# Turning the z and y rows of an attention stage by transposing transfers instead of matmuls

**Trace summary.** The page is one execution under the profiler, slowest core; times in us unless marked ns, Lnnn a source line. Parts: engine busy times, 40 slices in busy tenths (PEclk is TensorE's granted clock), DMA queues, the critical chain, the costliest instruction groups (busy, mean ns, idle before and its releaser), DMA issues. The chain is left out here.

```text
span 1793.5 us, 35498 instructions
## 1 busy us (share of the span) xinstructions
PE 1500.4 (84%) x10281; PEld 825.1 (46%) x10282; DVE 1258.6 (70%) x2750; ACT 829.4 (46%) x1241; POOL 1032.4 (58%) x1029
## 2 busy tenths in 40 slices
PE   5665899999999999999999999931888877677775
PEld 3321455555555555555555555520444433333332
DVE  6756777888787787878877888724667765555553
ACT  6755455555455555555555555511334433232331
POOL 0611555667666666766676666554556556666663
PEclk9877899999999999999999999965999997889888
DMA  5975122323222324222323222104444324444442
GB/s 180 234 195 183 62 80 80 136 82 121 88 79 75 125 74 135 79 79 86 123 82 113 78 79 74 63 25 148 130 136 140 123 95 134 144 143 149 140 137 73
DMA packets 116675, 201.81 MB, mean 113 GB/s; under 512 B 23699, under 2 KB 51475, under 8 KB 115848
## 3 DMA queue, kind: packets, MB, share of 16 engines
q1 hardware_dynamic: 88520, 129.99, 23.3%
q0 software_dynamic: 28096, 71.08, 12.8%
HBM read 120.75 MB, written 83.07 MB: 114 GB/s over the span
## 5 line engine op out<-in xcount | busy, mean ns | idle before, releaser
L719 PE MATMUL mix<-u_sb,pT 128*128 128x512 f16 (+1 forms) x1920 | 426.5, 380 | 15.0 <-ACT pT L822 8.2
L690 PE MATMUL scores<-m_sb,zT 128*128 (+2 forms) x2304 | 415.8, 340 | 3.4 <-ACT zT L802 3.4
L1514 PE MATMUL out_bank<-w_parts,y_columns 128*128 x1440 | 368.4, 411 | 0.0
L690 PEld LDWEIGHTS scores<-m_sb,zT 128*128 128x128 f16 x2304 | 224.3, 99 | 173.9 <-issue 4.9
L719 PEld LDWEIGHTS mix<-u_sb,pT 128*128 128x128 f16 (+1 forms) x1920 | 183.3, 98 | 229.5 <-issue 11.7
L1536 ACT COPY y_columns<-yT_bank 128x1024 f16<-128x1024 f16 x120 | 121.5, 1012 | 335.8 <-remote 164.8
L1514 PEld LDWEIGHTS out_bank<-w_parts,y_columns 128*128 128x128 f16 x1440 | 146.0, 105 | 169.4 <-issue 48.2
L1454 POOL DMA_INDIRECT got_ring<-x_mid,token x120 | 127.7, 1064 | 165.2 <-DVE token L1567 133.9
L807 ACT ACTIVATE expd<-expd 128x385 f32<-128x385 f32 (+1 forms) x192 | 104.9, 546 | 252.8 <-DVE expd L905 252.8
L1504 PE MATMUL yT_bank<-ident,y_rows_parts 128*128 128x128 f16 x960 | 78.3, 228 | 146.3 <-ACT y_rows_parts L1542 81.2
L1169 POOL TENSOR_TENSOR z_parts<-z,z_parts 128x512 f16<-128x512 f32 x64 | 89.4, 1397 | 148.1 <-ACT z_parts L795 148.1
(11 more groups left out here) (150 smaller groups left out, 2359.0 us busy)
## 6 DMA issues: line engine op xcount, KB each, us to landing
x_ln<-in_x_dram SPq DMA_DIRECT2D x64, 256.0 KB, 2.6
x_res<-in_x_dram SPq DMA_DIRECT2D x64, 256.0 KB, 2.8
x_mid<-x_out SPq DMA_DIRECT2D x64, 256.0 KB, 2.1
out_dram<-x_out SPq DMA_DIRECT2D x64, 256.0 KB, 2.4
w_raw<-in_L_ffn_expert_w_dram SPq DMA_DIRECT2D x64, 128.0 KB, 2.4
m_dram<-m_stage SPq DMA_DIRECT2D x32, 231.0 KB, 5.3
u_dram<-m_sb SPq DMA_DIRECT2D x48, 154.0 KB
m_sb<-m_dram SPq DMA_DIRECT2D x3, 2464.0 KB
```

Source lines behind the costliest of these rows:

```text
L690: last = pe.matmul(scores[k][:, 0:n], zT[:, s, zp, t, :], m, start=(t == 0 and (zp, mp) == PRODUCTS[0]), stop=(t == DT - 1 and (zp, mp) == ...
L719: last = pe.matmul(mix[:], pT[0:n, k, pp, :], u_sb[0:n, k, up, :], start=(k == 0 and (pp, up) == PRODUCTS[0]), stop=(k == KT - 1 and (pp, ...
L1514: last = pe.matmul(c.out_bank[s][:], yT[:, s, yp, t, :], w_parts[:, bass.ds(e, 1), t, wp, :].rearrange("p a n -> p (a n)"), start=(t == 0 ...
```

**Starting point.**

- time, median of 3 executions: 1794.45 us (1790.93 to 1797.47)
- profiled execution: 1795.37 us, its span 1793.5 us
- TensorE busy (PE): 1500.4 us, 84% of the span
- VectorE busy (DVE): 1258.6 us, 70%
- GpSimd busy (POOL): 1032.4 us, 58%
- ScalarE busy (ACT): 829.4 us, 46%
- DMA queue fed by the sync engine: 129.99 MB, 23.3% of 16 engines' span

**Computes.**

```
x = x + tanh(g_xattn) * attention(layernorm(x), ctx)   # its own layernorm first, 16 heads of 64, 77 keys
x = x + tanh(g_ffn) * experts(layernorm(x))

attention(x, ctx):  xn = layernorm(x) * gamma + beta;  q = xn @ w_q;  k, v = split(ctx @ w_kv)
                    out = softmax(q k^T / 8) v;  return (out @ w_out + b_out) * tanh(gate)
experts(x):         probs = softmax(x @ gate_w.T + gate_b);  weights, selected = top_k(probs, 2)
                    weights of the two null experts are dropped, the rest normalised
                    return sum over the chosen e < 8 of weight_e * (x @ expert_w[e] + expert_b[e])
```

**Patch.** In the attention stage z and y are no longer turned by TensorE into a PSUM bank and copied from there by ScalarE. The sync engine, which already issues all loads and stores of the stage, issues a transposing transfer from the rows (`z_parts`, `y_parts`) to the turned tiles (`zT`, `yT`) instead, 128 x 1024 float16 each, as soon as both parts of the rows are split and the turned tile's last reader is done. `yT` gets two buffers. The order of the sync engine's step is now: turn z of tile i+1, turn y of tile i-3, then what it did before. p is still turned on TensorE.

```diff
@@ -444,7 +444,7 @@
         x_spread = sb("x_spread", [P, 2, 1])
         y = sb("y", [P, 2, D])
         y_parts = sb("y_parts", [P, 2, 2, D], F16)
-        yT = sb("yT", [P, 2, DT, P], F16)
+        yT = sb("yT", [P, 2, 2, DT, P], F16)
         gate_raw = sb("gate_raw", [P, DT, GATES])
         gate_scaled = sb("gate_scaled", [P, DT, GATES])
         gate_parts = sb("gate_parts", [P, DT, 2, GATES], F16)
...
@@ -485,7 +485,6 @@
         pT_bank = [psum(f"pT_bank{k}", [P, 4, 2, P], F16) for k in range(3)]
         gate_bank = scores[1][:, GATE0:GATE0 + GROUP * GATES].rearrange("p (t g) -> p t g", t=GROUP)
         rank_bank = scores[1][:, RANK0:RANK0 + GROUP * TOP_K * EXPERTS].rearrange("p (t e) -> p t e", t=GROUP)
-        zT_bank = psum("zT_bank", [P, 2, DT, P], F16)
         mix = psum("mix", [P, D])
 
         affine_in = sem("affine_in")
...
@@ -597,11 +594,39 @@
                 sp.dma_start(w_raw[:, s, :], w_rows[bass.ds(i // 2, 1), s].rearrange("a p n -> (a p) n")).then_inc(
                     w_in[s], 16)
 
+            def turn_z(i, s):
+                sp.wait_ge(z_hi_ready, i + 1)
+                sp.nop(nofuse=True)
+                sp.wait_ge(z_lo_ready, i + 1)
+                sp.nop(nofuse=True)
+                if later(i, 2):
+
+                    sp.wait_ge(scores_ready, 3 * (i - 1))
+                sp.nop(nofuse=True)
+                sp.dma_start_transpose(out=zT[:, s].rearrange("p l t q -> p (l t) q"),
+                                       in_=z_parts[:, s].rearrange("p l d -> p (l d)")).then_inc(zT_in[s], 16)
+
+            def turn_y(i, s):
+                sp.wait_ge(y_hi_ready, i + 1)
+                sp.nop(nofuse=True)
+                sp.wait_ge(y_lo_ready, i + 1)
+                sp.nop(nofuse=True)
+                if later(i, 2):
+
+                    sp.wait_ge(gate_summed, i - 1)
+                sp.nop(nofuse=True)
+                sp.dma_start_transpose(out=yT[:, s].rearrange("p l t q -> p (l t) q"),
+                                       in_=y_parts[:, s].rearrange("p l d -> p (l d)")).then_inc(yT_in[s], 16)
+
             def store(i, s):
                 sp.dma_start(rows(x_mid, i), x_out[:, s, :]).then_inc(stored[s], 16)
                 sp.dma_start(rows(x_final, i), x_out[:, s, :]).then_inc(stored[s], 16)
 
-            def step(i, s, more=True, before=True):
+            def step(i, s, more=True, before=True, turns=True, turns_y=True):
+                if turns:
+                    turn_z(i + 1, 1 - s)
+                if turns_y:
+                    turn_y(i - 3, 1 - s)
                 if before:
 
                     sp.wait_ge(x_out_ready, i - 1)
...
@@ -627,13 +652,17 @@
 
 
                 i0 = b * TPB
-                step(i0, 0, before=not first)
+                step(i0, 0, before=not first, turns_y=not first)
                 if not first:
                     sp.wait_ge(mix_ready, i0)
                     for load in load_u(sp, u_sb, u_dram, b):
                         load.then_inc(u_in, 16)
-                step(i0 + 1, 1, before=not first)
-                with sp.Fori(0, TPB // 2 - 3) as q:
+                step(i0 + 1, 1, before=not first, turns_y=not first)
+                if first:
+                    step(2, 0, turns_y=False)
+                    for n in range(3, 6):
+                        step(n, n % 2)
+                with sp.Fori(2 if first else 0, TPB // 2 - 3) as q:
                     for k in range(2):
                         step(i0 + 2 * q + 2 + k, k)
                 if not last:
...
@@ -641,38 +670,29 @@
                         sp.wait_ge(scores_ready, 3 * i0)
                     load_m(sp, m_sb[:, bass.ds((b + 1) % 2, 1)], m_dram, b + 1).then_inc(m_in, 16)
                 for k in range(4):
-                    step(i0 + TPB - 4 + k, k % 2, more=not last)
+                    step(i0 + TPB - 4 + k, k % 2, more=not last, turns=not last or k < 3)
 
             for i in range(2):
                 sp.wait_ge(z_ready, i + 1)
                 load_x_ln(i + 2, i)
+            turn_z(0, 0)
             batch(0, first=True)
             with sp.Fori(1, BATCH - 1) as b:
                 batch(b)
             batch(BATCH - 1, last=True)
             for i in range(TILES - 2, TILES):
+                turn_y(i - 1, (i - 1) % 2)
                 sp.wait_ge(x_out_ready, i + 1)
                 store(i, i % 2)
+            turn_y(TILES - 1, (TILES - 1) % 2)
             for s in range(2):
                 sp.wait_ge(stored[s], 32 * TILES // 2)
 
         @block.tensor
         def _(pe):
-            def transpose_z(i, s):
-
-                pe.wait_ge(z_hi_ready, i + 1)
-                pe.wait_ge(z_lo_ready, i + 1)
-                pe.wait_ge(zT_ready, i)
-                if later(i, 4):
-                    pe.wait_ge(yT_ready, i - 3)
-                for part in range(2):
-                    for t in range(DT):
-                        last = pe.transpose(zT_bank[:, part, t, :], z_parts[:, s, part, t * P:(t + 1) * P], ident16[:])
-                last.then_inc(zT_summed, 1)
-
             def score(i, s, q, turn):
 
-                pe.wait_ge(zT_ready, i + 1)
+                pe.wait_ge(zT_in[s], 8 * (i - s) + 16)
                 if later(i, TPB):
                     pe.wait_ge(m_in, 16 * (i // TPB))
                 for k in range(3):
...
@@ -721,18 +741,8 @@
                                              stop=(k == KT - 1 and (pp, up) == PRODUCTS[-1]))
                 last.then_inc(mix_ready, 1)
 
-            def transpose_y(i, s):
-                pe.wait_ge(y_hi_ready, i + 1)
-                pe.wait_ge(y_lo_ready, i + 1)
-
-                pe.wait_ge(zT_ready, i + 4 if not isinstance(i, int) or i + 4 <= TILES else TILES)
-                for part in range(2):
-                    for t in range(DT):
-                        last = pe.transpose(zT_bank[:, part, t, :], y_parts[:, s, part, t * P:(t + 1) * P], ident16[:])
-                last.then_inc(yT_summed, 1)
-
-            def gate(i, q, turn):
-                pe.wait_ge(yT_ready, i + 1)
+            def gate(i, s, q, turn):
+                pe.wait_ge(yT_in[s], 8 * (i - s) + 16)
                 if isinstance(i, int) and i == 0:
                     pe.wait_ge(gate_split, 3)
...
@@ -744,7 +754,7 @@
                 pe.wait_ge(less_ready, 3 * (i + 3) + 2 if not isinstance(i, int) or i + 3 < TILES else 3 * TILES)
                 for t in range(DT):
                     for yp, gp in PRODUCTS:
-                        last = pe.matmul(gate_bank[:, (turn + 1) % GROUP], yT[:, yp, t, :], gate_parts[:, t, gp, :],
+                        last = pe.matmul(gate_bank[:, (turn + 1) % GROUP], yT[:, s, yp, t, :], gate_parts[:, t, gp, :],
                                          start=(t == 0 and (yp, gp) == PRODUCTS[0]),
                                          stop=(t == DT - 1 and (yp, gp) == PRODUCTS[-1]))
                 last.then_inc(gate_summed, 1)
...
@@ -771,18 +781,13 @@
                     score(i, s, q, turn)
                 if live(i - 1):
                     transpose_p(i - 1)
-                if live(i + 1):
-                    transpose_z(i + 1, 1 - s)
                 if turn == 0 and live_group(q - 2):
                     rank(i, q - 2)
                 if live(i - 3):
-                    gate(i - 3, q, turn)
+                    gate(i - 3, 1 - s, q, turn)
                 if live(i - 1):
                     mix_values(i - 1)
-                if live(i - 2):
-                    transpose_y(i - 2, s)
-
-            transpose_z(0, 0)
+
             run(pe, step)
 
         @block.scalar
...
@@ -790,16 +795,10 @@
             def split_z(i, s):
 
                 act.wait_ge(affine_done, 2 * i + 2)
-                if not isinstance(i, int) or i >= 2:
-                    act.wait_ge(zT_summed, i - 1)
+                if later(i, 2):
+                    act.wait_ge(zT_in[s], 8 * (i - s))
+                    act.nop(nofuse=True)
                 act.copy(z_parts[:, s, 0, :], z[:, s, :]).then_inc(z_hi_ready, 1)
-
-            def copy_zT(i, s):
-                act.wait_ge(zT_summed, i + 1)
-                if not isinstance(i, int) or i >= 2:
-
-                    act.wait_ge(scores_ready, 3 * (i - 1))
-                act.copy(zT[:, s], zT_bank[:]).then_inc(zT_ready, 1)
 
             def exponent(i, s, k):
                 n, c0 = BANK_HEADS[k] * KEYS, HEAD0[k] * KEYS
...
@@ -827,22 +826,15 @@
             def split_y(i, s):
                 act.wait_ge(y_ready, i + 1)
                 if later(i, 2):
-                    act.wait_ge(yT_summed, i - 1)
+                    act.wait_ge(yT_in[s], 8 * (i - s))
+                    act.nop(nofuse=True)
                 act.copy(y_parts[:, s, 0, :], y[:, s, :]).then_inc(y_hi_ready, 1)
-
-            def copy_yT(i):
-                act.wait_ge(yT_summed, i + 1)
-
-                act.wait_ge(gate_summed, i)
-                act.copy(yT[:], zT_bank[:]).then_inc(yT_ready, 1)
 
             def exponent_gap(g):
```

(11 more changed lines are left out.)

**Estimate beforehand.** TensorE was taken to bound the attention stage; removing the turns of z and y saves 57 us over 64 tiles, less some 8 us for unhidden transfers and small waits, giving 1746 us, range 1728 to 1870.

**After the run.** New time over old: 1.0089, so slower.

| | before | with the change |
|---|---|---|
| median of 10 executions each | 1795.84 us | 1812.62 us (1805.56 to 1822.64) |
| ratio, 95% interval | | 1.0089 (1.0066 to 1.0113) |
| profiled execution | 1795.37 us, span 1793.5 | 1808.46 us, span 1806.7 |
| TensorE busy | 1500.4 us, 84% | 1466.0 us, 81% |
| ScalarE busy | 829.4 us, 46% | 707.2 us, 39% |

The kernel is 0.9% slower. The two profiled spans differ by 13.2 us. From the start of the attention stage's first mix to the end of its last they differ by 13.8 us (979.7 us before, 993.5 us after); the third stage takes 547 us in both.

What follows compares the result with a forecast made beforehand.

Steps and rivals of the forecast that it cites:

- TensorE bounds the kernel: Attention stage: TensorE busy 95 to 96 of each hundred us, ScalarE 53 to 55; one 128-token tile takes 15.06 us of TensorE.
- the 0.89 us a tile: TensorE time held by the turns of z and y in each attention tile, all claimed to set the stage's end.
- The 57 us come out whole: Attention stage: 0.89 us saved over 64 tiles is gained in full if each transfer pair lands within y's 7.4 us.
- 0.44 and 0.45 us for each tile: TensorE time of the turns of z and y in a tile, read from the starts of their neighbours.
- give nothing by themselves: The two removed ScalarE copies lie on an engine with room, so their going was claimed to gain nothing.
- the open question: Sync queue: price of a 256 KB transposing transfer, absent from the trace; a plain one lands in 2.8 us.
- The rival that was put as strongest: Transposing transfers hold the sync queue about 9 us, a pair 18 us, 3 us more per tile: about 1985 us; slower: 0.38.
- The 7.4 us of room that y was given: In a tile's step, the gate wants y after the scores and turn of p, 7.4 us in; the pair must land by then.
- The 8 us set aside for the first z and the last y: Estimated loss of some 8 us for the unhidden first and last transfers of the stage and for small waits.

**Why the prediction was wrong.**

Predicted were 1746 us, 49 less than before; measured were 1812.6, 17 more. Three words used below: the choice of experts takes four tiles of 128 tokens at a time, which is a group; the first tiles of the stage and the last have no such work yet and are called free tiles; the rank is the small TensorE product, once in a group, that orders the chosen experts by VectorE's one-hot rows.

**The main cause.** Taking the turns of z and y off TensorE gained nothing in the groups, because a second chain, which holds none of the turns, keeps the group at about the length that TensorE gave it: it took 61.76 us before and 61.77 us after. The chain goes from the end of a mix through VectorE (x_out, moments, normalisations, the subtraction of the maxima), through ScalarE (an exponential, and behind it in ScalarE's order the copy of the turned p) to the next mix, and once in four tiles through the one-hot rows and the rank. With turns and transfers both left out, the group was still 61.75 us. With the normalisation of y, 0.54 us a tile, taken off VectorE, the groups of the changed kernel fell by 0.7 to 1.15 us, to 60.62 at the least, and those of the kernel before by only 0.18, to 61.58 us. With no gain there, the stage became 13.8 us longer in the profiles: 11.5 us at the batch boundaries, 5.3 of them mixes at a fallen clock, 4.7 us of such mixes in the groups and 1.0 in the last mix, less gains of some 3 us elsewhere.

**TensorE bounds the kernel, so "all of" the 0.89 us a tile "is on the path".** This step failed. TensorE was busy for 95 to 99 of 100 us, its pieces stood back to back in the tile that was read, and 15.06 us was indeed its own time. But a tile paced by TensorE says nothing of how close the next chain is. The trace before had a hint: in one tile of four TensorE waited 0.65 us for VectorE, and that tile took 16.58 us, not 15.06. Only TensorE's and ScalarE's busy shares were weighed; VectorE's 77 to 80 us of 100, with its waits for ScalarE in between, were left out.

**"The 57 us come out whole", 0.44 and 0.45 us for each tile.** They did not even in free tiles, which fell from 15.06 to 14.55 us, 0.51 us. The turn of z had stood between the turn of p and the mix and had hidden ScalarE's copy of p; without it the mix starts 0.69 us after the gate's product instead of 0.31, with TensorE idle for 0.24 us in a free tile and for 1.09 us in the tile in which VectorE is latest.

**The two ScalarE copies that go "give nothing by themselves".** Right as to gain, but their removal had a cost. With a 1 us copy gone, GpSimd's subtraction for the low part of z starts 0.31 us before VectorE's normalisation of p instead of 0.72 us after it, and VectorE's instruction takes 2.15 instead of 1.44 us, in 13 of 64 tiles against one. The kernel without transfers shows the same 13, so it is not the transfers; with useless turns put back on TensorE it was 14, so it is not the turns. The times agree with the Trainium skill, "SBUF — State Buffer", section "Who interferes with whom": a VectorE instruction with two SBUF inputs contends with a GpSimd instruction that reads SBUF, the lock is exclusive, and the order of issue decides who blocks. Here GpSimd's ends at 642.15 us, and 1.44 us later is 643.59; VectorE's ended at 643.46, 0.13 us sooner. What the slow instruction costs is seen in the changed kernel with y's normalisation on ScalarE, where it came and went by itself: the tile took 15.17 us with it and 14.70 without. So up to about 0.5 us of the group's 61.77 (an estimate from these two) is this side effect, and without it the chain would still have kept most of the 3.6 us from showing; no edit took it away alone.

**The price of a transposing transfer, "the open question".** The rival that was put as strongest, a transposing transfer that holds the queue for 9 us, did not come: it lands in 3.5 to 4.1 us in the middle of a batch. The measured time lies between the forecast and that rival's 1985 us by neither's mechanism. The transfers cost time only at the three boundaries, by their place: the sync engine waits for the last mix that reads the value matrix, issues 2.3 MB of load, and only then the transfers of z and y, and the gate waited 4.7 to 5.6 us for y. The 7.4 us of room that y was given were read from the middle of a batch. Without the transfers the kernel took 1803.5 us, so they cost about 9 of the 17 us. With z and y turned ahead of the load the gate's wait went and the time did not (1812.4 us): the mix then waited up to 4.2 us for the value matrix, and the clock fell behind that wait at each boundary. The wait for the value matrix is as long without any transfer (3.0 to 4.4 us, against 2.05 to 2.43 before): at the boundary, too, what TensorE no longer does is waited for, behind the load.

**The 8 us set aside for the first z and the last y.** They were not needed: the first mix starts at 202.7 us instead of 202.9, and from the end of the last mix to the third stage it is 63.5 us in both.

**Not forecast: the clock.** Before the change TensorE's granted clock was 1.00 from 200 to 1170 us. After it, TensorE stood idle for 1.77 us ahead of each rank and 4.7 to 5.6 us at the boundaries, and the clock fell to the lower of its two levels behind some of these waits; a mix then took 7.9 to 9.3 us instead of 6.64. With 1.5 us of useless turns in the wait ahead of the rank the falls there were gone and the time was 1805.5 instead of 1812.6 us.

**What stays open.** In the first tile of six groups VectorE waits for the first bank of scores for 0.56 to 1.33 us (0.8 to 1.0 us in each group before) though TensorE's modelled end of that bank is earlier; the records don't say why. Without the transfers that wait is gone and the group as long, so it does not set the length. And 57 us of useless turns on TensorE in the changed kernel left it at 1818.2 us: TensorE's time is worth about a tenth of its length there (6 of 57 us by the medians, which are hardly clear of nothing; 0.33 of 3.6 us in a group). A return to before was expected from it in the groups, and one tile of four stayed at 15.43 instead of 15.06 us, the tile with the slow normalisation of p.

**What to carry to other kernels.**

An engine that is busy for 95% and more sets the pace only until the next chain is reached: before pricing work taken off it, take one whole period (here four tiles, not one), follow the loop that does not hold that work, and credit no more than the distance between the two. Look at what the removed work was hiding (here ScalarE's copy of p) and at what starts sooner without it (here GpSimd's subtraction, beside which VectorE's instruction took 2.15 instead of 1.44 us). A transfer that replaces compute gets a place in a queue; its room has to be read where that queue is fullest.

**What the runs showed of the hardware.**

- A transposing transfer of 256 KB from SBUF to SBUF on the sync queue takes 1.25 us to issue in the median, where a plain one takes 0.35, and lands in 3.5 to 4.1 us, where a plain one of 256 KB takes 2.6 to 2.9. Right behind the 2.3 MB load it took 4.6 to 5.3 us to issue and landed in about 10 us.
- Useless matmuls in a wait can pay: 24 turns of 128 x 128 (1.50 us) ahead of the rank, where TensorE otherwise waits 1.77 us, kept the clock at 1.00 over the mix behind it, which took 6.64 us and up to 8.32 us without them.
- A VectorE instruction with two SBUF inputs (the normalisation of p, 128 x 1232 float32) and a GpSimd one that reads SBUF (128 x 512) slowed each other by the order of their starts, in all eight profiles: where VectorE was first, or level with GpSimd, its own took 1.44 us and GpSimd's 1.3 to 2.5; where GpSimd was first, by 0.01 to 0.4 us, its own took 1.15 to 1.20 us and VectorE's 2.12 to 2.44.
